# Row stores of a two-pass channel-mixing kernel: four transfers over 16 channels in place of 16 over one

### What is the reference?

```python
def reference(x, weights, bias):
    # Y = sum over the 15 ways of joining in-axes (i0, i1) with out-axes (o0, o1):
    #   einsum('bc' + axes, 'co' -> 'bo' + axes) / N per axis summed away
    return x + _L0_conv_ref(_gn(x), weights, bias)
```

### Which lines change?

A piece's row stores are cut by quarter in place of by channel. Before, one transfer carries one channel: 4 neighbouring partitions, 16 rows of 1 KB of each. After, one transfer carries one quarter: 16 partitions, every fourth one, 16 rows of 1 KB of each, in the form that the row loads already have (`direct_dram`, `piece_side`). The bytes, the rows of 1 KB and the order of the pieces stay the same. The counts that wait for the stores change with the number of transfers.

```diff
-PIECE_STORES = C * 16
+PIECE_STORES = Q * 16
...
             def store_piece(at_block, kk):
-                r, s = at_block
-                for c in range(C):
-                    rows = out[c, bass.ds(r * B, B), bass.ds(s * B, B)].rearrange("(q m) s -> q m s", q=Q)[:, kk * 2 * M_UNIT:(kk + 1) * 2 * M_UNIT, :]
-                    slot = result[UPPER + c * Q:UPPER + (c + 1) * Q, (kk % 2) * PIECE:(kk % 2 + 1) * PIECE]
-                    pool.dma_start(rows, slot.rearrange("p (m s) -> p m s", s=B)).then_inc(direct_stored[kk % 2], 16)
+                for rr in range(Q):
+                    pool.dma_start(direct_dram(out, at_block, kk, rr), piece_side(result, UPPER, kk, rr)).then_inc(direct_stored[kk % 2], 16)
```

### What does the profiler show before the change?

The page is one execution under the profiler, slowest core; times in us unless marked ns, Lnnn a source line. Parts: engine busy times, 40 slices in busy tenths (PEclk is TensorE's granted clock), DMA queues, the critical chain, the costliest instruction groups (busy, mean ns, idle before and its releaser), DMA issues.

```text
span 2943.0 us, 31570 instructions
## 1 busy us (share of the span) xinstructions
PE 1977.9 (67%) x5594; PEld 686.1 (23%) x5594; DVE 2398.3 (81%) x2102; ACT 1287.0 (44%) x2840; POOL 1699.0 (58%) x2756
## 2 busy tenths in 40 slices
PE   5666666665767667666676676666766776777775
PEld 0000000012322222222232222222222222222222
DVE  7777777768898999998998999999999997555553
ACT  5566566652443333434344334333433343444443
POOL 0000000002687777877777787877877788666777
PEclk7666666667888888887887887888887888888888
DMA  9999999997799999999999999999999999999997
GB/s 404 421 421 421 421 422 422 421 354 147 208 277 259 279 269 243 271 266 266 265 279 250 265 270 273 275 277 263 269 266 274 259 296 267 221 221 216 219 205 125
DMA packets 571652, 842.34 MB, mean 286 GB/s; under 512 B 178190, under 2 KB 473102, under 8 KB 538766
## 3 DMA queue, kind: packets, MB, share of 16 engines
q1 hardware_dynamic: 202384, 428.17, 43.8%
q0 software_dynamic: 220160, 270.38, 36.3%
q10 hardware_dynamic: 148990, 142.68, 16.3%
HBM read 570.75 MB, written 268.44 MB: 285 GB/s over the span
## 4 chain that ended last, share of the span: by engine, by line
issue 48%; DMA 21%; ACT 11%; POOL 6%; ACTq 5%; POOLq 3%; PE 3%; DVE 1%; SPq 1%; DVEq 0%
DMA turned<-in_x 12%; DMA out<-result 7%; ACT mixed_in L404 6%; POOL out L340 5%; ACTq L262 4%; ACT result L456 4%; POOLq L340 3%; PE psum L542 2%; DMA mixed_in<-in_x 2%; POOL out L344 1%; SPq L257 1%; ACT mixed_in L399 1%; DVE mixed_in L634 0%; POOLq L344 0%; PE psum L548 0%
## 5 line engine op out<-in xcount | busy, mean ns | idle before, releaser
L340 POOL DMA_DIRECT2D out<-result x2304 | 1435.2, 623 | 1095.8 <-ACT result L456 782.7
L542 PE MATMUL psum<-mixed_in,mix 128*128 128x512 f32 x2304 | 1296.6, 715 | 698.7 <-ACT result L456 461.6
L456 ACT ACTIVATE result<-psum,per_row_now 128x256 f32<-128x256 f32 x2304 | 862.5, 502 | 1208.2 <-DMA out<-result 733.6
L634 DVE STREAM_TRANSPOSE mixed_in<-turned 64x2048 f32<-64x2048 f32 x288 | 1058.0, 3674 | 7.1
L733 DVE STREAM_TRANSPOSE turned<-result 64x2048 f32<-64x2048 f32 x224 | 824.3, 3680 | 117.4 <-ACT result L456 71.3
L542 PEld LDWEIGHTS psum<-mixed_in,mix 128*128 128x128 f32 x2304 | 514.5, 231 | 1361.5 <-issue 1238.2
L489 PE MATMUL psum<-turned,result 128*32 128x512 f32 x2048 | 424.2, 918 | 217.0 <-DMA turned<-in_x 217.0
L589 DVE BATCH_NORM_STATS2 result<-turned 128x6 f32<-128x512 f32 x640 | 394.6, 679 | 0.0
L344 POOL DMA_DIRECT2D out<-turned x448 | 263.7, 589 | 140.8 <-issue 120.2
L548 PE MATMUL psum<-along_now,spread 96*128 96x512 bf16 x1152 | 297.0, 379 | 7.3 <-ACT along_now L432 7.3
L399 ACT ACTIVATE mixed_in<-turned 128x2048 bf16<-128x2048 f32 x96 | 183.3, 1910 | 229.7 <-DMA turned<-in_x 229.7
(11 more groups left out here) (94 smaller groups left out, 111.8 us busy)
## 6 DMA issues: line engine op xcount, KB each, us to landing
turned<-in_x SPq DMA_DIRECT2D x256, 1024.0 KB, 14.3
mixed_in<-in_x SPq DMA_DIRECT2D x576, 256.0 KB, 9.7
out<-result POOLq DMA_DIRECT2D x2304, 64.0 KB, 6.7
turned<-in_x ACTq DMA_DIRECT2D x544, 256.0 KB, 10.5
out<-turned POOLq DMA_DIRECT2D x448, 256.0 KB, 7.5
turned<-in_x SPq DMA_DIRECT2D x32, 256.0 KB, 11.5
result<-in_weights ACTq DMA_DIRECT2D x31, 1.0 KB, 5.9
result<-in_consts SPq DMA_DIRECT2D x1, 290.5 KB, 5.3
```

The lines of the kernel that those rows point to most:

```text
L340: pool.dma_start(rows, slot.rearrange("p (m s) -> p m s", s=B)).then_inc(direct_stored[kk % 2], 16)
L456: one = nc.scalar.activation(result[:, lo:lo + B], banks[:, m, :], ACT.Identity, bias=per_row_now[:, par, k * M_UNIT + m:k * M_UNIT + m + 1])
L542: nc.tensor.matmul(banks[j], mix[:, :], mixed_flat[:, lo:lo + BANK], start=True, stop=False, skip_group_check=True)
L634: v.transpose(unit_side(mixed_flat, UPPER, k), unit_strips(UPPER, par, k)).then_inc(turned_ready, 1)
```

### How fast was the old version?

| | before |
|---|---|
| median time | 2,932.68 us |
| profiled execution, its span | 2,944.65 us, 2,943.0 us |
| VectorE busy | 2,398.3 us (81%) |
| TensorE busy (matmul) | 1,977.9 us (67%) |
| GpSimd busy | 1,699.0 us (58%) |
| ScalarE busy | 1,287.0 us (44%) |
| DMA queues, share of 16 engines | 43.8%, 36.3% (stores), 16.3% |
| row stores | 2,304 of 64 KB, median 6.7 us to landing |
| channel stores | 448 of 256 KB, median 7.5 us to landing |
| row loads, second pass | 576 of 256 KB, median 9.7 us to landing |

### What was expected?

The prediction took VectorE's transposes, 58.8 us per pair block, as the next bound once GpSimd's store issues shrank. Gains of 56 us (pair blocks) and 64 us (diagonal blocks) gave 2,933 - 120 = 2,813 us, between 2,730 and 2,925 us.

### What happened to the run time?

New time over old: 1.033, so slower.

The changed kernel took 3,032.97 us, the median of 4 runs (3,017.42 to 3,061.65); the kernel before took 2,934.8 us beside it. The ratio is 1.033, with a 95% interval of 1.024 to 1.042: slower by about 98 us. The profiled execution took 3,061.65 us, with a span of 3,060.0 us; it is the slowest of the four.

What follows compares the result with a forecast made beforehand.

Steps and rivals of the forecast that it cites:

- The gains of 56 and 64 us: Second pass: 2 us off each of 28 pair blocks (56 us) and 8 us off each of 8 diagonal blocks (64 us).
- Issue time: GpSimd: a store issue costs about 0.6 us whatever it carries; 1,728 fewer free about 1,200 us, most of it hidden.
- The wait for stores: ScalarE waited 493 us of 1,400 for row stores; the issue train shrinks from 11 to about 3 us per piece.
- I don't take that for a hard limit: Second pass: DMA engines busy 9 tenths at 216 to 280 GB/s, against 421 in the first pass, not a hard limit.
- The slower side: Second pass: 1 MB store bursts delay loads, TensorE's 102.5 us row wait grows by half, about 3,010 us; slower 0.08.

### Why was the prediction wrong?

The forecast was 2,813 us, with 2,730 to 2,925; 3,033 us were measured, beside 2,935 for the kernel before.

**The step that failed first: the new addresses were put at nothing.** The forecast took 56 us off the pair blocks and 64 off the diagonal ones. Its sum has no term for where the stores go in memory, and no reason for leaving it out; the bytes and the rows of 1 KB stay the same, the addresses written together do not. The changed stores write to 16 channels at once, at the same place in each, 16 MB apart, and this is the main cause of the loss. With the addresses alone altered, so that each of the four transfers wrote 256 rows of one channel (the right placing of the values is left out), and partitions, sizes and issuing kept, the kernel took 2,969 us, 1.004 of the kernel before in place of 1.033. About 2.9 of the 3.3 points, some 85 us, go back to the addresses; by the two intervals this is good to about one point. The order of transfers agrees: 16 transfers of four channels took 2,951 us when neighbours covered four quarters of the same channels, and 3,014 us when they covered one quarter of all 16, though there the partitions that neighbours read change as well.

The Trainium skill, in "DMA: Bandwidth & Descriptors", section "Latency and other measured facts", has a row on pitches of large powers of two: copies with 4 MiB between partitions' rows ran at about half the rate of those with 512 KiB, and its reason, streams that meet in the same memory channels, is called an inference there. This case agrees in direction, 16 MB apart against 128 KB: 56.3 against 49.1 us of engine time per MB stored (the time of the 16 DMA engines spent on stores, waiting included, over the MB, 1000 to 2400 us), between two kernels that differ in the addresses alone. Which part of the memory the streams meet in, no run here shows.

**The gains of 56 and 64 us: wrong, the second by half.** With the addresses altered and everything else of the change kept, GpSimd is as free as the forecast wanted, and the total is still that of before. In the profiled executions the pair blocks then took 1,829 us in place of 1,774, 55 longer where 56 shorter were forecast. The part behind them, the diagonal blocks, took 431 us in place of 464, so 33 of the 64 us came; 400 us of them hold 461 row products in place of 435. In the changed kernel itself the diagonal blocks took as long as before (461 us), and the pair blocks lost 118 us.

**Issue time: right.** The forecast was that a 256 KB issue costs no more than a 64 KB one. It measured 564 ns against 623, and GpSimd's busy time fell from 1,699 to 586 us.

**The wait for stores: right, but not worth its size.** The forecast took ScalarE's wait for row stores as the path to shorten. It fell from 493 to 21 us of 1,400. TensorE's wait for row loads rose from 103 to 476 us in its place.

**"I don't take that for a hard limit": wrong.** The forecast saw DMA engines busy 9 tenths throughout at 216 to 280 GB/s (in the second pass the page's slices run from 205 to 296, apart from the first and the last) and set that aside, because the first pass moved 421. But the first pass only loads, in rows of 8 KB; the second loads and stores in runs of 1 KB in memory. That traffic limits the second pass is shown for the kernel with one channel per transfer, by leaving out half of its row stores' bytes: 2,811 us in place of 2,969. For the kernel before, whose engines were busy 98% of the stretch from 1000 to 2400 us, it is likely and was not tested.

The Trainium skill advises larger transfers ("DMA: Bandwidth & Descriptors", section "Bandwidth"): at least 1 MiB for most of the peak rate, with those under 64 KB ruled by their descriptors. Four times the size, even with harmless addresses, brought the kernel no time, 1.004, though the engine time per MB stored did fall from 60.1 to 49.1 us; shape and addresses changed with the size.

**The slower side: right kind of wait, wrong reason and size.** The forecast's other end, 3,010 us, had TensorE's wait for rows grow by half because the stores come in bursts of 1 MB. The wait grew to more than four times, while the wait for stores nearly went; that the time came out near 3,010 is luck. The bursts are not the main reason: with the addresses altered the four transfers still came as close together, and most of the loss was gone. Spreading them with pauses of 1.8 us took 3,109 us, 1.047 of the kernel before, and 16 smaller transfers of the same shape took 3,063 us, 1.036. Nor is a long wait for rows a sign of the loss by itself: the kernel with one channel per transfer has the same wait (479 us) and almost the time of before. What went with the addresses was TensorE's wait for ScalarE's evacuations, from 57.1 to 2.9 us of 1,400.

**What stays open.** The kernel with one channel per transfer is still 0.4% above before (interval 0.01% to 0.77%), with row loads landing in 12.9 us and pair blocks 55 us longer. Whether the even spread of a transfer, its size or the closeness of the stores does that was not told apart. 16 transfers of 64 KB that each touch four channels, with all 16 side by side (1.018), lose less than 16 transfers of 64 KB that each touch all 16 (1.036); it was not tested why. And the row loads read 16 channels at once in every one of these kernels, also in the fast ones; what other addresses would do for them was not tried.

### What carries over to other kernels?

Before transfers are regrouped, write down which addresses are written at about the same moment: two groupings of the same bytes, and two orders of the same transfers, differed here by 2 to 3% of the kernel. Time freed on the engine that issues brought this kernel nothing in total, with DMA engines busy over 0.9 of the time; take bytes away once, as a test, to see whether traffic is the limit. Compare stage by stage: a total that stays the same can hide a stage that lost and one that gained. A wait that vanishes and comes back under another name, with less moved per us, is a reason to look for a shared resource behind both.

### What did the runs show of the hardware?

The time of an issue on GpSimd followed the shape and hardly the bytes: 623 ns for 4 partitions of 16 rows (64 KB), 512 ns for 16 partitions of 4 rows (64 KB), 563 ns for 16 partitions of 16 rows (256 KB). The kernel before also shows 178,190 packets under 512 B, the changed one 39,950, and this disappearance of small packets did not make it faster. TensorE's granted clock, 0.83 of full speed before and 0.80 after between 1000 and 2400 us, does not explain the loss: the kernel with one channel per transfer shows 0.80 too and takes nearly the time of before, and TensorE's busy time over the span fell from 1,978 to 1,909 us in the changed kernel.
